# Fillers on TensorE before attention's first turn, and layer statistics taken inside attention

### Which function is being tuned?

```python
x = x + jnp.tanh(g_xattn[0]) * _L0_xattn_ref(ctx_1024, _layernorm(x, axis=-1), ...)   # LN1 is the gate z of the mixer
x = x + jnp.tanh(g_ffn[0]) * _L0_ffn_ref(_layernorm(x, axis=-1), ...)
x = x + jnp.tanh(g_xattn[1]) * _L1_xattn_ref(_layernorm(x, axis=-1), ctx_1024, ...)
x = x + jnp.tanh(g_ffn[1]) * _L1_ffn_ref(_layernorm(x, axis=-1), ...)                 # experts
...
    # in _L1_xattn_ref
    q = _ln((x @ Wq + bq).reshape(b, s1, H, HD), qn_w, qn_b)
    ctx = _attn(qT, k.transpose(0, 2, 1, 3), v.transpose(0, 2, 1, 3))          # 496 context rows
    ctx_dca = _attn(qT, k_dca.transpose(0, 2, 1, 3), v_dca.transpose(0, 2, 1, 3))  # the last 16
    return (ctx + DCA_WEIGHT * ctx_dca) @ Wo + bo
```

### What does the change do?

It issues 7 more unused products behind the rows of the queries' scaling, 4 ahead of `scores_dca` with two waits in front of them (for the raw queries, and for VectorE's last reading of the banks that hold the rows), and 16 behind the scores of turn 2. The output statistics of a token tile are taken right after its rows are final, those of tiles 0 to 2 inside attention, in a buffer of their own (`st4`), and LN1's statistics of the next batch in turns 16, 17, 18 and 20. Only the last tile's stay at the end of a batch, and only batch 0 takes LN1's in the old place.

```diff
--- before.py
+++ after.py
@@ -68,6 +68,7 @@
 RG = 32
 B_AT, C_AT = DR, RG + DR
 JOIN_AT = (15, 23)
+STATS_AT = (16, 17, 18, 20)
 FIRST_TASK = 2
 TASKS = 2 * LT + 1
 DENSE = 8
@@ -149,6 +150,7 @@
     aff = sb("aff", [P, 6])
     wsum = sb("wsum", [P, (KT + 2 * KC) * H])
     st6 = sb("st6", [P, LT, 6])
+    st4 = sb("st4", [P, LT, 6])
     mv = sb("mv", [P, LT, 2])
     std = sb("std", [P, LT])
     rstd = sb("rstd", [P, LT])
@@ -974,6 +976,7 @@
                 dense(DENSE, 2)
                 pe.wait_ge(rrow_ready.sem, rrow_ready.at(b, 2))
                 rows_out(0, 4, sdr)
+                dense(7, 2)
 
                 def scores(it):
                     t, pair = divmod(it, H // 2)
@@ -1050,8 +1053,12 @@
                 scores(0)
                 pe.wait_ge(vbd_ready.sem, vbd_ready.at(b, 1))
                 scores(1)
+                pe.wait_ge(qc_ready.sem, qc_ready.at(b, KT))
+                pe.wait_ge(rb_used.sem, rb_used.at(b, 2 * KT))
+                dense(4, 4)
                 scores_dca()
                 scores(2)
+                dense(16, 4)
                 def heads_join(t):
                     pe.wait_ge(cT_sb.sem, cT_sb.at(b, t + 1))
                     for k in range(KT):
@@ -1302,15 +1309,16 @@
                 dve.scalar_tensor_tensor(out=X[:, b * LT + t, :], in0=ps[:, 6 + t % 2, :], scalar=tg[:, 2:3],
                                          in1=X[:, b * LT + t, :], op0=ALU.mult, op1=ALU.add).then_inc(o_added.sem, 1)
 
+            def out_stats(b, t):
+                dve.wait_ge(o_added.sem, o_added.at(b, t + 1))
+                return dve.bn_stats(st4[:, t, :], X[:, b * LT + t, :])
+
             def batch_end(b):
                 heads_added(b, 3)
-                dve.wait_ge(o_added.sem, o_added.at(b, LT))
-                for t in range(LT):
-                    i = dve.bn_stats(st6[:, t, :], X[:, b * LT + t, :])
-                o.mark(i)
+                o.mark(out_stats(b, 3))
                 o.wait()
                 for t in range(LT):
-                    i = dve.bn_aggr(mv4[:, b * LT + t, :], st6[:, t, :])
+                    i = dve.bn_aggr(mv4[:, b * LT + t, :], st4[:, t, :])
                 i.then_inc(batch_done.sem, 1)
 
             mixer_in(0, 0)
@@ -1329,7 +1337,8 @@
                 dve.memset(ps[:, 6:8, 0:1], 0.0).then_inc(dAp_zero.sem, 1)
                 dve.wait_ge(loaded, 16 * len(loads))
                 dve.wait_ge(batch_done.sem, batch_done.at(b, 0))
-                ln_stats(b, 0)
+                if b == 0:
+                    ln_stats(b, 0)
                 for e in range(KT):
                     dve.wait_ge(sp_ready.sem, sp_ready.at(b, e + 1))
                     i = dve.scalar_tensor_tensor(out=delta[:, e], in0=ps[:, e, :], scalar=vec("dt_b", e), in1=sp_ln[:, e],
@@ -1516,7 +1525,15 @@
                         heads_out(it // 8 - 1)
                     if it in JOIN_AT:
                         heads_added(b, JOIN_AT.index(it))
+                        out_stats(b, JOIN_AT.index(it))
+                    if b + 1 < B and it in STATS_AT:
+                        t = STATS_AT.index(it)
+                        i = dve.bn_stats(st6[:, t, :], X[:, (b + 1) * LT + t, :])
+                        if t == LT - 1:
+                            o.mark(i)
+                            ln_means(b + 1)
                 heads_added(b, 2)
+                out_stats(b, 2)
                 heads_out(LT - 1)
                 if b + 1 < B:
                     mixer_in(b, KT)
```

### Where does the old version spend its time?

The page is one execution under the profiler, slowest core; times in us unless marked ns, Lnnn a source line. Parts: engine busy times, 40 slices in busy tenths (PEclk is TensorE's granted clock), DMA queues, the critical chain, the costliest instruction groups (busy, mean ns, idle before and its releaser), DMA issues.

```text
span 2289.1 us, 35010 instructions
## 1 busy us (share of the span) xinstructions
PE 1862.4 (81%) x9819; PEld 1170.9 (51%) x9840; DVE 1605.4 (70%) x1950; ACT 1199.4 (52%) x2085; POOL 1125.7 (49%) x588
## 2 busy tenths in 40 slices
PE   3796897897896997995978998984888888888783
PEld 1343564343553433562434556433777777777673
DVE  7996466995567995557994556514877777877783
ACT  1553364552464453554543542004787787877783
POOL 5460261560351650551630540675777777776663
PEclk8798699898698898797988897997999999999997
DMA  5000000000000000000000005113676676776546
GB/s 209 0 0 1 10 1 1 0 0 1 10 1 1 1 0 12 1 1 1 0 0 1 1 1 202 38 51 89 153 164 127 155 170 143 158 154 151 123 52 109
DMA packets 52523, 131.37 MB, mean 57 GB/s; under 512 B 11258, under 2 KB 11706, under 8 KB 51270
## 3 DMA queue, kind: packets, MB, share of 16 engines
q0 software_dynamic: 32048, 62.79, 15.7%
q1 hardware_dynamic: 20374, 67.28, 8.7%
HBM read 203.33 MB, written 51.08 MB: 111 GB/s over the span
## 4 chain that ended last, share of the span: by engine, by line
PE 17%; issue 9%; DVE 7%; SPq 7%; POOL 4%; ACT 3%; DVEq 2%; DMA 2%; ACTq 1%; POOLq 0%
PE ps L1154 7%; POOL listd L535 4%; ACT wgup L757 2%; PE ps L1015 2%; DVE arena L1360 2%; DVE arena L1357 2%; DVEq L1651 1%; PE ps L988 1%; DMA region<-in_w_gu 1%; SPq L433 1%; SPq L424 1%; SPq L435 1%; SPq L425 1%; SPq L434 1%; SPq L426 1%
## 5 line engine op out<-in xcount | busy, mean ns | idle before, releaser
L523 POOL TENSOR_TENSOR arena<-arena,prob_scale 128x992 f32<-128x992 f32 x128 | 235.0, 1840 | 490.9 <-DVE prob_scale L1482 490.9
L517 POOL TENSOR_TENSOR arena<-arena,Cr 128x2048 f32<-128x2048 f32 (+1 forms) x60 | 263.3, 4389 | 302.0 <-DVE arena L1360 299.3
L555 POOL DMA_INDIRECT out<-region,meta x127 | 289.1, 2276 | 164.0 <-ACT region L789 114.5
L1652 DVE TENSOR_TENSOR wgup<-region,wgup 128x1536 fp32r<-128x1536 f32 x127 | 223.2, 1758 | 129.9 <-issue 97.3
L1154 PE MATMUL ps<-wgup,GTp 128*128 128x384 f32 x1524 | 307.1, 350 | 2.0 <-DVE GTp L1642 2.0
L1154 PE MATMUL ps<-wdnp,aTp 96*128 96x512 f32 x762 | 216.5, 421 | 109.7 <-DVE aTp L1666 109.6
L1154 PEld LDWEIGHTS ps<-wgup,GTp 128*128 128x128 f32 x1524 | 268.4, 194 | 4.3 <-DVE GTp L1642 2.7
L902 PE MATMUL ps<-arena,ident 128*128 128x512 f32 x512 | 241.1, 614 | 8.0 <-DVE arena L1374 6.3
L1469 DVE TENSOR_REDUCE nm<-ps 128x2 f32<-128x992 f32 x128 | 151.7, 1188 | 105.4 <-PE ps L988 105.3
L757 ACT ACTIVATE wgup<-region 128x1536 fp32r x127 | 189.4, 1491 | 68.0 <-issue 30.3
L547 POOL DMA_INDIRECT region<-Hd,meta x127 | 200.8, 1581 | 42.5 <-issue 38.4
(11 more groups left out here) (276 smaller groups left out, 3290.2 us busy)
## 6 DMA issues: line engine op xcount, KB each, us to landing
region<-in_w_gu SPq DMA_DIRECT2D x127, 768.0 KB
region<-in_w_dn SPq DMA_DIRECT2D x127, 384.0 KB
out<-region SPq DMA_DIRECT2D x1, 4352.0 KB, 15.5
Hd<-arena SPq DMA_DIRECT2D x16, 256.0 KB, 6.8
out<-X SPq DMA_DIRECT2D x16, 256.0 KB, 2.0
out<-out POOLq DMA_DIRECT2D x1, 4096.0 KB, 22.7
X<-in_x SPq DMA_DIRECT2D x1, 3072.0 KB
ctx<-in_ctxT SPq DMA_DIRECT2D x4, 512.0 KB, 3.6
```

Of the source, the lines that this page charges most:

```text
L517: pool.tensor_tensor(hs[n % 3][:, :e], hs[n % 3][:, :e], Cr[:, n % 2, :].unsqueeze(1).to_broadcast([P, e, L]), ALU.mult).then_inc(hc_ready ...
L523: pool.tensor_tensor(Pr[s][:, :, 0:MAIN], Pr[s][:, :, 0:MAIN], escale[:, s, :].unsqueeze(2).to_broadcast([P, 2, MAIN]), ALU.mult)\
L555: pool.indirect_dma_start((out, out2)[s % 2], bass.IndirectOffsetOnAxis(meta[:, s, 0:1].bitcast(U32), 0), Yb[:, s % 4], None, compute_op=A ...
L1652: dve.tensor_tensor(wgup[:, u % 2, 1], wgu[:, ds1(at)].rearrange("p a k f -> p (a k) f"), wgup[:, u % 2, 0], ALU.subtract).then_inc(wgu_lo, 1)
```

### How fast was the old version?

| | |
|---|---|
| median of 3 runs | 2300.26 us (2295.04 to 2308.51) |
| the profiled execution | 2290.85 us, span 2289.1 us |
| TensorE busy | 81% of the span |
| VectorE busy | 70% |
| ScalarE busy | 52% |
| GpSimd busy | 49% |
| mean granted TensorE clock | 0.898 of full |

### What happened to the run time?

Change in run time: +2.1%.

The changed kernel takes 2351.45 us (2346.94 to 2354.3) beside 2303.26 for the kernel before (medians of four): ratio 1.0208, interval 1.0177 to 1.0239. It is slower by 48 us, where 45 us less were forecast.

What follows compares the result with a forecast made beforehand. The prediction took TensorE to bound the kernel where the change acts: 2300.3 - 31 (clock, discounted from 36 in four batches) - 14 (statistics) = 2255 us, 8 times in 10 between 2236 and 2287.

Steps and rivals of the forecast that it cites:

- the term of 5 us a batch saved by faster first turns: First turns of attention: near 2.4 us each instead of some 3.9 until the clock would have risen anyway, 5 us saved.
- The other side: Ahead of the turns: clock falls despite fillers, first turn 5 us later; 20 us lost against 14 won gives 2306.
- turn 0 sooner: Before the first turn: clock holds, 10.5 us become about 6.2, less 0.3 for filler overrun; first turn 4 us sooner.
- the statistics: Batch boundaries: moving VectorE's statistics into its idle time in attention saves 4 us at three boundaries, 1.9 at the end, 14 in all.
- the logarithms as the new wait: Between batches: with one output statistic of 0.62 us left, ScalarE's logarithms, 392.53 to 394.7, become the wait.
- the 1.9 us forecast for the end: End of the last batch: 1.9 us saved by moving statistics, part of the 14 us in all.
- the 0.03 for slower: Whole kernel: chance 0.03 that the change is slower by over 0.5%.

### Why was the prediction wrong?

- **The cause.** The fillers lead the clock at full speed into the first turns, where TensorE pauses for 1.60 us until VectorE's copy. It falls behind this pause, 3.8 to 5.9 us behind the start of turn 0, and in three batches of four stays at 0.50 for 68 to 72 us, where before the low time was 27 to 38 us and began ahead of the turns. While the clock is low TensorE does the turns with hardly a pause (31.00 of 31.00 us busy), so each microsecond at half clock costs half a one: within the turns 229 us low instead of 89 make 70 us, and the turns took 73.2 us longer. With the fillers alone the kernel took 2375.7 us, and with the statistics alone 2278.0. With all fillers, and more of them in the pauses of the first turns, it took 2243.95, and the clock never fell in attention.
- **The step that failed** is the term of 5 us a batch saved by faster first turns, near 2.4 us each instead of 3.9, "until the clock would have risen anyway". It took for granted that TensorE does the first turns without a pause at full clock too, and that a clock held up to turn 0 stays up, or at worst comes back when it did before. Measured in place of the 5 us saved: turns longer by 23.5, -1.2, 24.8 and 26.0 us in the four batches. At full clock turns 0 and 1 took 3.73 and 3.22 us, little less than the 3.85 us of half clock, since TensorE waits in them. The trace of before shows why the assumption was open: all its full-clock turns come from the steady part, none from turns 1 to 3, which ran at half clock. Work at half clock takes up its waits; at full clock the same waits become pauses.
- **The other side**, the way in which the change could have lost, was drawn up with the wrong mechanism. It had the clock fall ahead of the turns, with 16 fillers at half clock, and came to 2306 us (by its own rows turn 0 would come 6.8 - 2.6 = 4.2 us later, not 5). The clock held through the fillers; the fall behind them is what cost, and it gave 2351. With the 16 left out the kernel took 2290.3 us; in its trace, of an execution of 2264.6 us, the clock fell as turn 0 began and the low stretches took 20 us.
- **Right in kind, too large: turn 0 sooner.** Forecast 4 us a batch. It starts 13.61 us behind the first scores in each batch instead of 17.67, 17.29, 14.29 and 15.92: 10.7 us in four, not 16, since the clock had already come back during these scores in the last two batches of before. The trace of before shows this, and the sum took batch 0 for all four. In batch 0 two errors cancel: the products with the last 16 context rows took 5.5 us where 6.2 were forecast, and the 16 fillers delay turn 0 by 1.0 us (12.62 us without them) where 0.3 was forecast.
- **Right: the statistics.** Forecast 14 us, with the logarithms as the new wait. Moved alone, they ended attention 13.8 us sooner, of which the three ways between attentions give 11.7 (12 forecast), and the kernel took 2278.0 us, 22 less than before; the 1.9 us forecast for the end can't be told from the spread of the expert stage. In the changed kernel VectorE then waits 0.87 us for ScalarE. Inside the turns they cost nothing. In the changed kernel the boundaries are shorter by 3.9 us each, but the stages between the attentions only by 3.3, 0.3 and 0.4 in all. In the last two of the three a low stretch in the projections of the queries lasted 7 us instead of 3; what took the rest of the gain there was not tried.
- **The range** of 2236 to 2287 us and the 0.03 for slower leave no room for a clock that is lost later than before. The gain forecast was there, and hung on the pauses of the first turns: with these filled the kernel took 2243.95 us, and the turns took 111.5 us in three batches and 105.7 in the last, 5.6 to 6.9 less than before.
- **What stays open.** The same turns with the same work came back to full clock after 14 or 17 us in some batches and after some 70 in others. Where the fall lay 5.7 to 5.9 us behind the start of turn 0 the stretch was long, in all six cases of the changed kernel and of the fillers alone; at 3.8 or 3.9 us it was 17 us, and at 6.4 or 6.5 us 14 (two cases each, one of each pair with a kernel that has 8 more products at turn 8, which came after the stretch had ended). Two products of some 0.8 us together, once at turn 8, ended the long kind: the low stretches were 34 us in all four batches, and the kernel took 2304.5 us. That may be by their own work or by the later place of the turns behind them; it speaks for a matter of how the repeated turns lie in time, but which of the two it is stays open. At the first turns, too, fillers that close the pauses and fillers that add dense work were not told apart.

The Trainium skill, "TensorE: Matmul & The Clock Gate", section "A second HAM failure mode: psum-queue depth-cycling", describes a kernel whose TensorE pauses briefly between groups of matmuls often enough that the clock goes back and forth. The fall behind a pause of 1.60 us agrees in that a short pause came before it; the going back and forth doesn't show here, as the clock fell once in the turns of a batch and stayed low for up to 72 us. The section "Seeing it yourself" of the same page of the Trainium skill warns that clock records were unreliable and that the clock was seen stuck at a quarter for over 50 us; here the records say 0.50 for 68 to 72 us, and the durations bear them out, 1.97 us against 1.09 for eight transposes.

### What carries over to other kernels?

In this kernel fillers paid when they covered the pauses up to where the engine runs steadily at full clock (2243.95 us); those that ended ahead of a stretch with pauses only moved the fall into it, and that cost more than the fall they prevented (2351.45 us). Instead of a filler one can also look at what makes the pause: here VectorE took the sums of the last 16 context rows, 1.20 us and 0.55 us for their reciprocals, ahead of the copy that TensorE waited for. Moving them was not tried. When a change raises the clock, list the waits of the stage behind it as they will be at full clock (the other engines don't become faster), and count half of the low time as the price if the engine is the bottleneck there. Try parts of a change alone: the statistics were worth 22 us in the median by themselves, 13.8 at the end of attention, and were hidden under the fillers' loss of 71 us there.

### What did the runs show of the hardware?

- TensorE's clock fell though the only idle time in the 5.70 us before was one pause of 1.60 us; in the 13.61 us ahead of these TensorE had been busy for 13.16.
- It then stayed at 0.50 for 68 to 72 us while the engine had no idle time at all for most of it (31.00 of 31.00 us busy), running transposes, scores and the weighing in repeated turns. The same turns kept the clock at 1.00 for 67 to 96 us where it had been up (66.17 of 67.00 and 94.85 of 95.68 us busy).
- Two bf16 products of 512 columns, once in a batch, took the total of low time in four batches from 229 to 137 us and the median from 2351 to 2304 us. Sixteen products between the scores of turn 2 and turn 0 had cost 61 us (2290.3 without them, 2351.45 with them).
